# A state-space layer with a clipped scan: the first fill of a tile three tiles ahead of the scan in place of two

## The chip, the cores and the metric

The kernel runs on one core of a Trainium2 chip. The metric is the device time of one execution in microseconds. Below, TensorE is PE, VectorE is DVE, ScalarE is ACT, GpSimd is POOL and SyncE is SP in the profile's words; SPq is SP's queue of DMA issues, and PEld is TensorE's loading of weights.

## The reference

```python
xr, gate = jnp.split(x @ W_in.T, 2, axis=-1)          # x: 2 x 2048 x 512, inner width 1024
xr = xr + t_emb[:, None, :]
xc = silu(causal_conv_4_taps(xr, W_conv) + b_conv)
xn = layer_norm(xc) * ln_g + ln_b
Bm, Cm, dt = jnp.split(xn @ W_xproj.T, 3, axis=-1)     # 16 states each
dt = jnp.tanh(dt @ W_dt.T + b_dt) * 0.01
Ad = 1.0 + dt * -jnp.tanh(A_log)
Bd = Bm * jnp.minimum(norm(xn), 1.0)
def step(h, inputs):                                    # h: 16 x 1024 per batch, 2048 steps
    ad, bd, xt, ct = inputs
    h = jnp.clip(h * ad[:, :, None] + bd[:, :, None] * xt[:, None, :], -10.0, 10.0)
    return h, jnp.einsum('bd,bdh->bh', ct, h)
y = scan(step) + D * xn
return x + (y * silu(gate)) @ W_out.T
```

## The kernel before

The time axis is cut into 32 chunks of 128 steps (16 for each of the two batch rows, in turn). A chunk's clipped recurrence is turned into a scan with a lower and an upper bound that move with time: the state is first divided by the running product of the decays, and then `ks = min(max(ks, low), high)` steps along time. A chunk has 32 tiles of 128 channels x (4 states x 128 steps), so 1024 tiles in all.

A tile passes through these stations. Each is one line of the code, and each engine runs them in its own fixed program order:

- `fill` (L537), PE: four matmuls of the stacks `xs` and `ts` write the lower bound into one bank of `ps_fill`, a ring of RING = 4 banks. It waits until the tile four before it has been scanned (`since(pe, "scanned", g - RING + 1)`). Fill 0 of a chunk also waits for the DMAs that bring the chunk's stacks.
- `copy_low` (L744), ACT: copies the bank to `low` in SBUF, also a ring of four.
- `widen` (L546), PE: one matmul that adds the span between the bounds onto the same bank, which makes it the upper bound. It waits for the copy.
- `scan` (L950), DVE: `ks` from `low` and the bank.
- `weigh` (L1047), POOL: `ks` times C, into `prod`, a ring of HOLD = 4.
- `flip` (L573), PE: four transposes that add `prod` into `ps_y`, LAG = 4 tiles behind.

PE's loop makes the order of the work. For each s of 0 to 31, here called slot s, it issues

```python
widen(s + 1); fill(s + AHEAD); jobs_at(2 * s); flip(s - LAG); jobs_at(2 * s + 1)
```

with the indices of the neighbouring chunk where s + AHEAD or s - LAG leaves the chunk. ACT issues `copy_low(s + AHEAD)` at the head of slot s, and then its side work of points 2s and 2s + 1. With AHEAD = 2, slot 30 holds fill 0 of the next chunk, and the fill of slot s needs scan s - 2.

Beside this runs all other work of the layer as jobs at fixed points of the same loop, in two banks of `ps_job`: `z` (points 0 and 1), `gate` (4 to 7 and 16 to 19), `out` (21 to 25), `zT`, `dt` and `h0` (27 to 31), `xr` (32 to 39), `nb` and `mb` (40, 41), `conv` (42 to 45 and 50 to 53), `carry` (46 to 49), `xt` (55 and 58). Point 2s lies in slot s, so point 40 is in slot 20. The jobs prepare the next chunk, or the one after it. DVE, ACT and POOL have side work at the same points. Three pieces of it matter here. In slot 0 DVE takes the statistics of the next chunk (`bn_stats`, L817) and in slot 1, behind scan 2, it makes `z` (L833), for which the first `gate` matmul waits. After `h0` DVE updates the state `h1` (L886, L890) and makes `pf`, `bc` and `bnd` (L892 to L908), a block of side work in slots 15 and 16 that is followed by scans 18 to 21; behind scan 21 it multiplies the gate (L938) and makes `nbh` and `nbl` (L858, L860). From those ACT makes `bqm` (L727), which frees the bank for the first `conv` job in slot 21.

After its weigh of slot 21 POOL makes `tth` and `ttl` (L1027). SP then issues twelve transfers into `ts` (L384) and three into `xs` (L388). These complete the stack on which fill 0 of the next chunk waits.

Of the kernel before, what the change touches and what calls it, by code (L numbers as in the profile page):

```python
# [37 lines left out]
WS = 64.0  # L38
EPS = 1e-5
RING = 4  # L40
AHEAD = 2
LAG = 4
HOLD = 4

# [40 lines left out]
def build(nc, A, out, scratch, r_dram, c_dram):  # L85
    F, H = mybir.dt.float32, mybir.dt.float16
    ALU, ACT = mybir.AluOpType, mybir.ActivationFunctionType
    with ExitStack() as S:
# [125 lines left out]
        def exists(k, off):  # L214
            return not isinstance(k, int) or 0 <= k + off < STEPS
# [181 lines left out]
        def _(pe):  # L397
# [125 lines left out]
            def fill(k, p, s):  # L523

                g = TILES * k + s
                u, q = divmod(s, NQ)
                if s == 0:
                    if isinstance(k, int) and k == 0:
                        pe.wait_ge(sem["fixed_in"], N_FIXED)
                    pe.wait_ge(sem[f"xstack_in{p}"], N_XSTACK * pair(k, p, 0))  # L530
                    pe.wait_ge(sem[f"stack_in{p}"], N_STACK * pair(k, p, 0))
                    pe.wait_ge(sem[f"bound_in{p}"], N_BOUND * pair(k, p, 0))
                    pe.wait_ge(sem[f"h1_in{p}"], N_H1 * pair(k, p, 0))
                since(pe, "scanned", g - RING + 1)
                o = ps_fill[:, s % RING].rearrange("d (n t) -> d n t", n=QN)
                for jj in range(NSUB):
                    last = mm(o[:, :, SUB * jj:SUB * (jj + 1)], xs[:, p, jj, u * P:(u + 1) * P],  # L537
                              ts[:, p, jj, q * QN * SUB:(q + 1) * QN * SUB].rearrange("s (n t) -> s n t", n=QN),
                              start=(jj == 0), stop=(jj == NSUB - 1))
                last.then_inc(sem["filled"], 1)  # L540

            def widen(k, p, s):

                q = s % NQ
                pe.wait_ge(sem["low_copied"], TILES * k + s + 1)
                mm(ps_fill[:, s % RING], pick[:], spans[:, p, q * BANK:(q + 1) * BANK], start=False, stop=True,  # L546
                   skip_group_check=True).then_inc(sem["bounded"], 1)
# [29 lines left out]
            def jobs_at(k, p, point):  # L577
                for m, (first, parts, *_) in enumerate(JOBS):
                    if first <= point < first + parts:
                        job(k, p, m, point - first)  # L580

            def body(k, p):
                for s in range(TILES):
                    if s + 1 < TILES and exists(k, 0):
                        widen(k, p, s + 1)
                    elif s + 1 == TILES and exists(k, 1):
                        widen(k + 1, 1 - p, 0)
                    if s + AHEAD < TILES and exists(k, 0):
                        fill(k, p, s + AHEAD)
                    elif s + AHEAD >= TILES and exists(k, 1):  # L590
                        fill(k + 1, 1 - p, s + AHEAD - TILES)
                    jobs_at(k, p, 2 * s)
# [11 lines left out]
        def _(act):  # L604
# [136 lines left out]
            def body(k, p):  # L741
                def copy_low(k, s):
                    act.wait_ge(sem["filled"], TILES * k + s + 1)
                    copy(low[:, s % RING], ps_fill[:, s % RING]).then_inc(sem["low_copied"], 1)  # L744

                for s in range(TILES):
                    if s + AHEAD < TILES and exists(k, 0):
                        copy_low(k, s + AHEAD)
                    elif s + AHEAD >= TILES and exists(k, 1):
# [343 lines left out]
```

## Time and profile before

| | |
|---|---|
| median of 3 runs | 2358.8 us (2358.24 to 2360.06) |
| the profiled execution | 2361.14 us, span 2359.3 us |
| PE busy | 2142.5 us (91%) |
| DVE busy | 1786.4 us (76%) |
| ACT busy | 1146.0 us (49%) |
| POOL busy | 1804.2 us (76%) |
| mean granted clock of PE | 0.986 |
| DMA engines, mean busy share | 15% |
| the chain that ended last | PE 38%, DVE 16%, ACT 13%, issue 11%, SPq 10%, DMA 6%, POOL 6% |

Busy shares are means over all chunks. PE's matmuls overlap one another, so that its 91% does not mean that it works at its peak. The chain is followed back from the last instruction to what released each step; "issue" is time in which an engine waited for nothing that the profile shows. A granted clock of 1.00 is 2.4 GHz, and 0.50 is 1.2 GHz.

### The profile page before, as it was taken

The page shows a single profiled execution, that of the slowest core. Times are in us where ns is not written, and L with a number is a line of the kernel's source. Part 1 is how long each engine was busy: PE and PEld are TensorE (multiplying, and loading weights), DVE is VectorE, ACT ScalarE, POOL GpSimd, SP SyncE. Part 2 cuts the span into 40 slices and gives each one's busy share as a digit, 9 for nine tenths or more (in the row PEclk, how much of TensorE's full clock was granted, in tenths as well). Part 3 has the DMA queues.
Part 4 walks back from the last instruction along what each step waited for, and adds up shares of the span by engine and source line. Part 5 has one row for each costly group of instructions (what it writes and reads, how often), then busy time and mean ns, then how long its engine had stood idle before and what let it go on. Part 6 is the DMA issues. An engine that isn't in the chain of part 4 may idle for free.

```text
span 2359.3 us, 48234 instructions
## 1 busy us (share of the span) xinstructions
PE 2142.5 (91%) x18112; PEld 1581.7 (67%) x18112; DVE 1786.4 (76%) x2173; ACT 1146.0 (49%) x2602; POOL 1804.2 (76%) x1416
## 2 busy tenths in 40 slices
PE   4589999999999999999999999999999999999988
PEld 4466667666767666667766667666667776667755
DVE  4368877778877778877778877778877777877876
ACT  3254554454554454455455455455445455455443
POOL 3178777788777788877788877788877788887786
PEclk9799999999999999999999999999999999999989
DMA  4111111111111111111111111111111111111110
GB/s 155 47 49 42 36 44 55 57 57 39 36 44 54 57 57 40 36 44 53 57 57 41 35 44 53 57 57 41 35 44 53 57 57 43 40 40 51 52 53 14
DMA packets 77744, 117.05 MB, mean 50 GB/s; under 512 B 17925, under 2 KB 46981, under 8 KB 72901
## 3 DMA queue, kind: packets, MB, share of 16 engines
q1 hardware_dynamic: 77512, 113.98, 15.3%
q8 instruction: 144, 2.36, 0.4%
q14 instruction: 88, 0.71, 0.1%
HBM read 59.40 MB, written 9.18 MB: 29 GB/s over the span
## 4 chain that ended last, share of the span: by engine, by line
PE 38%; DVE 16%; ACT 13%; issue 11%; SPq 10%; DMA 6%; POOL 6%; POOLq 0%; DVEq 0%; ACTq 0%
PE ps_y L573 8%; SPq L384 8%; PE ps_job L442 7%; PE ps_fill L546 5%; DMA xs<-xl 5%; DVE ks L950 5%; PE ps_fill L537 4%; ACT low L744 4%; PE ps_job L454 4%; PE ps_job L483 4%; POOL prod L1047 3%; DVE h L890 2%; ACT bqm L727 2%; DVE pf L892 2%; ACT xn L642 2%
## 5 line engine op out<-in xcount | busy, mean ns | idle before, releaser
L1047 POOL TENSOR_TENSOR prod<-ks,crep 128x512 f32<-128x512 f32 x1024 | 1302.6, 1284 | 491.0 <-PE ps_y L573 364.3
L950 DVE TENSOR_TENSOR_SCAN ks<-low,ps_fill 128x512 f32<-128x512 f32 x1024 | 1228.7, 1211 | 438.4 <-PE ps_fill L546 427.7
L744 ACT COPY low<-ps_fill 128x512 f32<-128x512 f32 x1024 | 598.0, 584 | 747.8 <-PE ps_fill L537 747.7
L573 PE MATMUL ps_y<-c_sb,prod 128*128 128x128 f32 x4096 | 620.5, 274 | 0.6 <-POOL prod L1047 0.6
L573 PEld LDWEIGHTS ps_y<-c_sb,prod 128*128 128x128 f32 x4096 | 472.1, 142 | 107.1 <-issue 49.4
L546 PE MATMUL ps_fill<-spans,pick 128*128 128x512 f16 x1024 | 394.3, 385 | 75.9 <-ACT low L744 74.0
L537 PEld LDWEIGHTS ps_fill<-ts,xs 128*128 128x128 f16 x4096 | 314.4, 98 | 174.8 <-issue 33.5
L537 PE MATMUL ps_fill<-ts,xs 128*128 128x128 f16 x4096 | 398.3, 220 | 23.3 <-DMA xs<-xl 11.0
L454 PE MATMUL ps_job<-xr,diag 128*128 128x128 f32 x2048 | 277.5, 280 | 47.3 <-ACT bqm L727 31.4
L454 PEld LDWEIGHTS ps_job<-xr,diag 128*128 128x128 f32 x2048 | 248.9, 192 | 56.6 <-issue 56.6
L546 PEld LDWEIGHTS ps_fill<-spans,pick 128*128 128x128 f16 x1024 | 101.5, 99 | 214.6 <-ACT low L744 173.8
L437 PE MATMUL ps_job<-x,w_in 128*128 128x128 f16 x3072 | 212.6, 220 | 31.6 <-DVE h L886 13.8
L442 PE MATMUL ps_job<-w_in,x 128*128 128x512 f16 x768 | 209.6, 382 | 10.0 <-DVE z L833 10.0
L437 PEld LDWEIGHTS ps_job<-x,w_in 128*128 128x128 f16 x3072 | 187.6, 98 | 38.3 <-issue 36.9
L483 PE MATMUL ps_job<-w_out,yT 128*128 128x512 f16 x768 | 191.2, 379 | 1.5 <-DVE yT L925 1.5
L483 PEld LDWEIGHTS ps_job<-w_out,yT 128*128 128x128 f16 x768 | 72.5, 98 | 56.5 <-DVE yT L925 1.7
L442 PEld LDWEIGHTS ps_job<-w_in,x 128*128 128x128 f16 x768 | 69.4, 98 | 48.0 <-issue 16.8
L1003 POOL TENSOR_TENSOR xn<-xn,row_b 128x1024 f32<-128x1024 f32 x32 | 75.4, 2357 | 2.5
L1001 POOL TENSOR_TENSOR xn<-xn,row_g 128x1024 f32<-128x1024 f32 x32 | 75.2, 2351 | 1.6 <-ACT xn L642 1.6
L1021 POOL TENSOR_TENSOR xc<-xn,row_d 128x1024 f32<-128x1024 f32 x32 | 75.4, 2355 | 0.0
L654 ACT ACTIVATE gate<-ps_job 128x512 f32<-128x512 f32 x64 | 38.2, 597 | 74.0 <-PE ps_job L442 74.0
L706 ACT ACTIVATE xr<-ps_job,conv_b 128x128 f32<-128x128 f32 x256 | 73.0, 369 | 2.1
(125 smaller groups left out, 2280.3 us busy)
## 6 DMA issues: line engine op xcount, KB each, us to landing
crep<-c_dram SPq DMA_DIRECT2D x32, 1024.0 KB, 5.3
xs<-xh SPq DMA_DIRECT2D x256, 62.0 KB
xs<-xl SPq DMA_DIRECT2D x224, 64.0 KB
xf<-in_xT SPq DMA_DIRECT2D x32, 256.0 KB, 5.1
res<-in_x SPq DMA_DIRECT2D x32, 256.0 KB, 5.1
out_dram<-res SPq DMA_DIRECT2D x32, 256.0 KB, 8.1
ts<-tth SPq DMA_DIRECT2D x128, 32.0 KB
ts<-tth SPq DMA_DIRECT2D x128, 31.0 KB
```

Source lines behind the costliest of these rows:

```text
L384: sp.dma_start(ts[r + lead:r + SUB, pn, jj], half[a + lead:a + SUB].rearrange("s n t -> s (n t)")).then_inc(stack, 16)
L437: last = mm(ps[:, e * P:(e + 1) * P], w_in[:, a, c, d:d + P], x16[:, q, b, c, :], start=(c == n == 0), stop=(c == CB - 1 and n == 2))
L442: last = mm(ps, x16[:, q, a, c, :], w_in[:, b, c, DI + i * BANK:DI + (i + 1) * BANK], start=(c == n == 0), stop=(c == CB - 1 and n == 2))
L454: last = mm(ps[:, e * P:(e + 1) * P], diag[:, tap, d, :], xr[:, q, d, tap:tap + P], start=(tap == 0), stop=(tap == TAPS - 1))
L483: last = mm(ps, yT[:, a, c, :], w_out[:, b, c, :], start=(c == n == 0), stop=(c == DB - 1 and n == 2))
L537: last = mm(o[:, :, SUB * jj:SUB * (jj + 1)], xs[:, p, jj, u * P:(u + 1) * P], ts[:, p, jj, q * QN * SUB:(q + 1) * QN * SUB].rearrange("s ...
L546: mm(ps_fill[:, s % RING], pick[:], spans[:, p, q * BANK:(q + 1) * BANK], start=False, stop=True, skip_group_check=True).then_inc(sem["bou ...
L573: last = mm(ps_y[:, u // 4, cut], prod[:, s % HOLD, e, :], ident, start=False, stop=(u % 4 == 3 and q == 3 and e == QN - 1), is_transpose= ...
L744: copy(low[:, s % RING], ps_fill[:, s % RING]).then_inc(sem["low_copied"], 1)
L950: nc.vector.tensor_tensor_scan(ks[:, u % 2, QN * q:QN * (q + 1)].rearrange("d n t -> d (n t)"), low[:, s % RING], ps_fill[:, s % RING], 0. ...
L1003: tt(xn[:, q], xn[:, q], row_b[:], ALU.add).then_inc(sem["xn_done"], 1)
L1047: tt(prod[:, i % HOLD], ks[:, u % 2, part], crep[:, p, part], ALU.mult).then_inc(sem["weighed"], 1)
```

## The change

The constant AHEAD is 3 in place of 2. PE's slot s issues the fill of tile s + 3, and ACT copies that tile in the same slot. Fill 0 of the next chunk stands in slot 29. The rings keep four banks, so the fill of slot s waits for scan s - 1 in place of scan s - 2. Nothing else is different: the same instructions run, in another order on PE and ACT.

```diff
 RING = 4
-AHEAD = 2
+AHEAD = 3
 LAG = 4
 HOLD = 4
```

## Rows read from the trace of the kernel before

Times are from the span's start. In rows of the timeline: start, us, engine, line, what is written and read, count, and in brackets the idle time before it and what ended it.

**Rows 1.** Waits of PE from 120 to 2260 us: total us, times, longest.

```profile
PE ps_fill L546 <- ACT low L744: 64.4, 186, 2.1
PE ps_job L454 <- ACT bqm L727: 30.0, 30, 1.9
...
PE ps_job L454 <- DVE xl L918: 8.9, 30, 0.3
...
PE ps_fill L537 <- DMA xs<-xl: 4.2, 16, 0.5
```

**Rows 2.** The chain that ended last, the last transfers before a boundary: start, us, what.

```profile
1019.28 0.58 SPq L388
...
1019.91 5.10 DMA xs<-xl
```

**Rows 3.** Timeline of PE around one chunk boundary, slots 29 to 31, and `gate` in slot 2.

```profile
1023.26 0.39 PE L546 MATMUL ps_fill<-spans,pick 128*128 128x512 f16 x1 [0.23 <-ACT low L744]
1023.49 0.39 PE L537 MATMUL ps_fill<-ts,xs 128*128 128x128 f16 x4
1023.71 0.60 PE L446 MATMUL ps_job<-c_sb,xr 128*128 128x128 f32 x4
1024.16 0.60 PE L573 MATMUL ps_y<-c_sb,prod 128*128 128x128 f32 x4
1024.59 0.38 PE L546 MATMUL ps_fill<-spans,pick 128*128 128x512 f16 x1
1025.10 0.38 PE L537 MATMUL ps_fill<-ts,xs 128*128 128x128 f16 x4
...
1026.16 0.39 PE L546 MATMUL ps_fill<-spans,pick 128*128 128x512 f16 x1 [0.23 <-ACT low L744]
...
1032.20 0.81 PE L442 MATMUL ps_job<-w_in,x 128*128 128x512 f16 x3 [0.21 <-DVE z L833]
```

**Rows 4.** Waits of PE from 1004 to 1025.3 us, slots 21 to 30.

```profile
PE ps_fill L546 <- ACT low L744: 1.3, 3, 0.6
```

**Rows 5.** Timeline of DVE: scans 18 to 21; scans 0 and 1, and the statistics behind them.

```profile
998.07 4.53 DVE L950 TENSOR_TENSOR_SCAN ks<-low,ps_fill 128x512 f32<-128x512 f32 x4
...
1026.59 2.51 DVE L950 TENSOR_TENSOR_SCAN ks<-low,ps_fill 128x512 f32<-128x512 f32 x2 [0.36 <-PE ps_fill L546]
1029.02 0.67 DVE L817 BATCH_NORM_STATS2 st<-xc 128x6 f32<-128x512 f32 x1
```

**Rows 6.** Timeline of PE: the fill of slot 19, and the widen that opens slot 20.

```profile
998.44 0.39 PE L537 MATMUL ps_fill<-ts,xs 128*128 128x128 f16 x4
...
1000.45 0.38 PE L546 MATMUL ps_fill<-spans,pick 128*128 128x512 f16 x1
```

**Rows 7.** Waits of PE from 1025.3 to 1070 us, slots 30 to 20.

```profile
PE ps_fill L546 <- ACT low L744: 0.7, 3, 0.2
```

**Rows 8.** Timelines of POOL (behind slot 5) and of DVE (slot 15).

```profile
1038.20 3.90 POOL L1047 TENSOR_TENSOR prod<-ks,crep 128x512 f32<-128x512 f32 x3 [1.17 <-PE ps_y L573]
...
1058.25 0.15 DVE L849 TENSOR_TENSOR first_decay<-ad,p_end 16x1 f32<-16x1 f32 x1 [0.51 <-ACT ad L688]
```

**Rows 9.** Stretches: length; PE, PEld, DVE, ACT, POOL busy; granted clock, DMA share, GB/s.

```profile
438.00:446.00 8.00, 6.11 (x51) 5.17 (x50) 4.38 (x7) 2.83 (x11) 6.11 (x6) 1.00 0.35 146
...
2255.00:2263.20 8.20, 6.27 (x44) 3.54 (x42) 7.78 (x9) 3.96 (x8) 8.20 (x7) 1.00 0.07 25
2263.30:2270.00 6.70, 5.94 (x19) 3.27 (x20) 6.67 (x13) 1.17 (x2) 4.33 (x4) 0.50 0.36 104
...
2291.30:2294.30 3.00, 3.00 (x18) 2.28 (x19) 1.16 (x1) 1.17 (x2) 1.27 (x1) 0.56 0.00 0
```

**Rows 10.** Timeline of PE in those stretches.

```profile
441.70 1.13 PE L454 MATMUL ps_job<-xr,diag 128*128 128x128 f32 x8 [1.89 <-ACT bqm L727]
...
2263.25 0.61 PE L546 MATMUL ps_fill<-spans,pick 128*128 128x512 f16 x1 [1.74 <-ACT low L744]
...
2264.96 0.61 PE L546 MATMUL ps_fill<-spans,pick 128*128 128x512 f16 x1
```

## The prediction

> **What bounds the kernel now.** I read the waits first. TensorE is busy 91% of the span, and its largest wait is `widen` for the copy that ScalarE makes of the tile (L546 on L744): 64.4 us between 120 and 2260 us, in 186 places [rows 1]. That is the wait an earlier fill should remove. But in the same stretch TensorE also waits 30.0 us in the first `conv` job for `bqm`, and at 16 of 31 chunk boundaries a little for the DMA of the next chunk's stack, 4.2 us together.
>
> The chain of waits says why the last one matters [rows 2]. GpSimd finishes `ttl` in slot 21; only then does SyncE issue twelve `ts` and three `xs` transfers, the last at 1019.91, which lands 5.10 us later, at 1025.01. TensorE's timeline shows fill 0 of the next chunk at 1025.10, and `widen(31)` in front of it at 1024.59 [rows 3]. Without a wait the fill stands 0.23 behind its widen (1023.26 to 1023.49), so it waited 0.28 us. So the chunk is as long as the loop stack transfer, fill 0, TensorE's slots up to the `h0` job, VectorE's block on `h1` and `pf`, `bqm`, `conv`, `ttl`, transfers. The reader is to see that TensorE has only 0.28 us of slack against that loop.
>
> **Slot 29.** The first fill of the next chunk moves from slot 30 to slot 29, where TensorE now issues fill 31 at 1023.49. It needs the same stack, which the change doesn't hasten. Between slot 21 and here TensorE waits three times for the copy, 1.3 us as shown [rows 4]; these waits vanish, since the copy now has a slot more. Each costs TensorE more than it shows, because a group of matmuls otherwise starts before the last one's end: after a flip 0.43 later (1024.16 to 1024.59), where the row lasts 0.60. That is 1.3 + 3 x 0.16 = 1.8 us, of which I take 1.4, as the `conv` jobs also wait for VectorE there (8.9 us in 30 places, [rows 1]). It is no gain: TensorE merely comes to the stack sooner, at 1023.49 - 1.4 = 1022.1, plus the 0.37 of slot 19 below 1022.5, and waits until 1025.10 + 0.37 = 1025.47: 3.0 us, 2.8 of it seen as idle.
>
> What is queued behind that fill is late next: the `xt` transposes (1023.71 to 1024.16, 0.45), flip 25 (0.43), and only then `widen(31)`. With T for the start of fill 0, widen(31) now stands at T - 0.51; after the change at T + 0.22 + 0.45 + 0.43 = T + 1.10, and scan 31 0.43 later, at T + 1.53 (as widen at 1026.16 and scan at 1026.59 [rows 3, 5]). VectorE had been fed until then; now scans 31, 0 and 1 follow back to back at 1.13 us each (four in 4.53) [rows 5], and `bn_stats` starts at T + 1.53 + 3 x 1.13 = T + 4.9. Before, it started at 1029.02 = T + 3.92. From there to `z` VectorE runs without a pause, and `gate` already waits 0.21 for it (1032.20) [rows 3]. So `gate` is **1.0 us later** in every chunk. TensorE's own work would allow it sooner; the bounds are 0.5, if half of it is slack on VectorE, and 1.6, the whole shift of widen(31) from T - 0.51 to T + 1.10.
>
> **Slot 19.** Fill 22 now needs scan 18 in place of scan 17. VectorE has just done its block on `h1`, `pf`, `bc` and `bnd`: scan 18 starts at 998.07 and ends by 999.29, while TensorE issues slot 19's fill at 998.44 [rows 6]. That is a new stall of 0.85 us here, and it goes on as follows: fill at 999.35, 2.01 us of unchanged work to widen(21) (998.44 to 1000.45), so 1001.36, and scan 21 at 1001.79. VectorE would have reached it at 1001.42 (998.07 + 3.35). Scan 21, the gating behind it, `nbh`, `bqm`, the conv job and thus `ttl` are **0.37 us later**. Bounds: 0, if the 30 waits for `bqm` of 1.0 us swallow it, and 0.85. In no other slot of this chunk but the next one, which moves with slot 19, did scan s-1 end after the fill of slot s.
>
> **What comes back.** Between the boundary and slot 16 three waits of 0.7 us shown, 0.7 + 3 x 0.17 = 1.2 us of cost, vanish as well [rows 7]. Two lie in the slots next to the boundary, where VectorE is now the limit, as just counted (they are in the 1.0). The third, 0.4, and some tenths too small to be listed shorten TensorE's way to `dt` and `h0`; VectorE sits idle 0.51 us there for `ad`, and beyond that it is held by a run of GpSimd which begins after the flip of slot 5 (1038.20) and is not touched [rows 8]. I take **-0.5 us**; bounds 0 and -1.2.
>
> Sum without TensorE's clock: 1.0 + 0.37 - 0.5 = +0.87 us a chunk, times 31 boundaries +27 us.
>
> **TensorE's clock.** The stall of slot 29 lies among the lightest slots, with no side job but `xt`. Before 2263.25 TensorE sat idle for 1.74 us in such a stretch (busy 6.27 of 8.20 us), and for the next 6.7 us the granted clock was 0.50, its level of 1.2 GHz [rows 9, 10]. An idle time of 1.89 us before 441.70, between heavy jobs, did not lower it (1.00, 2.4 GHz, over 438 to 446). The new stall is 2.8 us, between light slots: it is nearer to the first. I take it that the clock falls at some 26 of 31 boundaries, an estimate from these two cases. Its price: at half clock a light slot takes 1.71 us (2263.25 to 2264.96) against 0.22 + 0.43 + 0.22 = 0.87. From the landing to widen(1) TensorE needs 1.10 + 2 x 0.87 = 2.84 at full clock and about 2.2 + 2 x 1.71 = 5.6 at half. VectorE covers 0.5 of that. If the half clock lasts past all of it, as those 6.7 us, the price is 2.2 us; if for some 3 us (0.56 over 2291.30 to 2294.30, behind the one long stall for a stack), 1.2. I take 1.6: 26 x 1.6 = **+42 us**. Bounds 0 and 31 x 2.2 = 68.
>
> The Trainium skill, "TensorE: Matmul & The Clock Gate" (HAM oscillation — how this bites in real kernels), tells of a kernel that waits for a DMA between short bursts of matmuls and runs cold in each burst; by that every boundary is hit, and the sum is 27 + 50. The same section's rule of thumb for a gap that is harmless would let this stall pass, and the sum is 27; the row at 2263.25 speaks against it. Both are weighed as cases below.
>
> Total on the profiled execution's own time of 2361.1 (span 2359.3): 2430. The median of the runs is 2.3 us lower, which gives 2428. I put it at 2425, as slack that I overlooked would rather shorten it.
>
> **The rivals.**
> *The clock stays up.* The stall is one piece, and the slots around it do carry matmuls; the gap of 1.89 us passed. Then 2358.8 + 27 = 2386, with bounds of 2368 and 2400 (a sum of 0.3 and 1.35 a chunk). Chance 0.24.
> *Faster: the stack is in time.* If something on the way (scan, `bqm`, GpSimd's order) lets the transfers go 1.4 us or more sooner a chunk, slot 29 costs nothing and the removed waits reach the end: 64.4 us shown, so 2359 - 64 = 2295. For it speaks that the wait for the stack is only 0.28 us now; against it, that fill 0 follows the landing within 0.1 us, that fifteen issues of 0.6 us [rows 2] and a landing of 5.1 us are untouched, and that scan 21 becomes later. It decides from a landing before 1023.9 in the boundary of rows 3. Chance 0.09. The Trainium skill, "Perfetto Trace Analysis" (Optimizing Tensor Performance, Matmuls), says that matmul groups should rotate through banks so that one's evacuation overlaps the next one's matmuls; that is this case, with the 64.4 us as its price.
> *No change.* Slot 19's 0.37 is swallowed by the wait for `bqm`, slot 29 costs 0.5, the way back gives 0.5 and the clock stays: 2359, within 5. Chance 0.05.
> *Worse.* The half clock lasts long everywhere, and the later `z` and GpSimd's run add up: 2455 to 2480. Chance 0.06.
> The forecast's case, 2400 to 2455, keeps 0.56.
>
> The range reaches from 2368 (lower end of the second case) to 2455 and leaves out the faster case, no change and the worst, 0.20 together. A measurement of this kernel tells 0.2%, 5 us, from no change: faster 0.09, same 0.05, slower 0.86.
>
> **What the profile after would show.** L546 waits for ScalarE's copy nearly gone; fill 0 (L537) waiting for the DMA `xs<-xl` about 2.8 us at each boundary, some 85 us in all; 31 waits of L537 for scans L950 of 0.3 to 1.3 us, in slot 19; the wait of `gate` for `z` grown by up to 0.8; TensorE's granted clock below 1.00 around the boundaries, its mean some 0.96 in place of 0.99. I am wrong if fill 0 waits for less than 1 us, if the clock stays at 1.00 (then 2386), or if slot 19's stall moves `ttl`.

## The result, and the profile after

The changed kernel takes 2406.3 us (median of 4 runs, 2403.26 to 2418.65) against 2359.4 us for the kernel before on the same chip. The ratio is 1.0209, with a 95% interval of 1.0172 to 1.0246: slower by 47 us, clear of the noise. The prediction said 2425, with a range of 2368 to 2455. The profiled execution took 2403.26 us, with a span of 2401.3 and a mean granted clock of TensorE of 0.982 (0.986 before). The other three had 0.973, 0.982 and 0.979, and the slowest is the one with the lowest clock.

Waits of TensorE after, from 120 to 2300 us, as total us, times and longest:

```profile
PE ps_fill L537 <- DMA xs<-xl: 97.7, 30, 3.5
PE ps_fill L537 <- DVE ks L950: 39.0, 30, 1.5
PE ps_job L437 <- POOL x L1015: 30.7, 30, 1.1
PE ps_job L442 <- DVE z L833: 18.8, 30, 0.7
PE ps_job L454 <- DVE xl L918: 10.6, 30, 0.4
...
PE ps_fill L546 <- ACT low L744: 0.2, 1, 0.2
```

The wait that the change is about, `widen` for ScalarE's copy, went from 64.4 us [rows 1] to 0.2. Four others stand in its place: fill 0 for the stack, 3.3 us at every boundary; the fill of slot 19 for scan 18, 1.3 us in every chunk; the `xr` job for GpSimd's low half of x, 1.0 us; and `gate` for `z`, 0.6 us. The wait for `bqm`, 30.0 us before, is gone.

The timeline of TensorE after, in slots 19 and 20, and around the next boundary, slots 29 to 30 and `gate`:

```profile
1159.16 0.40 PE L537 MATMUL ps_fill<-ts,xs 128*128 128x128 f16 x4 [1.29 <-DVE ks L950]
...
1161.18 0.38 PE L546 MATMUL ps_fill<-spans,pick 128*128 128x512 f16 x1
...
1181.74 0.38 PE L546 MATMUL ps_fill<-spans,pick 128*128 128x512 f16 x1
1185.36 0.38 PE L537 MATMUL ps_fill<-ts,xs 128*128 128x128 f16 x4 [3.23 <-DMA xs<-xl]
1185.58 0.60 PE L446 MATMUL ps_job<-c_sb,xr 128*128 128x128 f32 x4
1186.02 0.60 PE L573 MATMUL ps_y<-c_sb,prod 128*128 128x128 f32 x4
1186.45 0.38 PE L546 MATMUL ps_fill<-spans,pick 128*128 128x512 f16 x1
...
1193.41 0.81 PE L442 MATMUL ps_job<-w_in,x 128*128 128x512 f16 x3 [0.67 <-DVE z L833]
```

VectorE's timeline in the same chunk (`bc`, scans 18 to 20, scan 21; then scans 31, 0 and 1, and the statistics):

```profile
1155.74 1.36 DVE L900 TENSOR_TENSOR bc<-zT,pf 16x128 f32<-16x128 f32 x1
...
1157.90 3.42 DVE L950 TENSOR_TENSOR_SCAN ks<-low,ps_fill 128x512 f32<-128x512 f32 x3
1161.59 1.22 DVE L950 TENSOR_TENSOR_SCAN ks<-low,ps_fill 128x512 f32<-128x512 f32 x1 [0.27 <-PE ps_fill L546]
...
1186.87 3.44 DVE L950 TENSOR_TENSOR_SCAN ks<-low,ps_fill 128x512 f32<-128x512 f32 x3 [3.26 <-PE ps_fill L546]
1190.23 0.67 DVE L817 BATCH_NORM_STATS2 st<-xc 128x6 f32<-128x512 f32 x1
```

With T the start of fill 0 (1185.36), widen(31) stands at T + 1.09, scan 31 at T + 1.51, the statistics at T + 4.87 and `gate` at T + 8.05. Before they stood at T - 0.51, about T - 0.1, T + 3.92 and T + 7.10 [rows 3, 5]. From scan 18 to scan 21 it is 3.69 us, where it was 3.35, and VectorE now idles 0.27 us there for `widen`.

The chunk, counted from fill 0 to the next fill 0 in the timeline, had a median of 70.35 us before and has 71.68 now (chunks 2 to 29). From medians over these chunks, events after minus events before, each counted from T of its chunk:

| event | later by, us |
|---|---|
| `gate` starts | 0.96 |
| GpSimd ends its low half of x | 0.98 |
| VectorE starts the clip of `h1` (L890) | 0.24 |
| scan 18 starts | 0.86 |
| scan 21 starts | 1.20 |
| `ttl` is done | 1.25 |
| next fill 0 | 1.34 |

The clip's row needs a word more. Before, the clip starts at T + 37.07 in 14 of these 28 chunks and at T + 38.03 in the other 14, and the median lies between. Now it starts at T + 37.8 in nearly all.

The clock did not fall at most boundaries. In the profiled execution it fell at four of the 30 between 150 and 2300 us. This is the first of them, TensorE's timeline and then the stretch (length, busy times of PE, PEld, DVE, ACT and POOL, granted clock, DMA share, GB/s):

```profile
895.94 0.38 PE L537 MATMUL ps_fill<-ts,xs 128*128 128x128 f16 x4 [3.18 <-DMA xs<-xl]
...
897.25 0.58 PE L537 MATMUL ps_fill<-ts,xs 128*128 128x128 f16 x4
...
898.48 0.63 PE L546 MATMUL ps_fill<-spans,pick 128*128 128x512 f16 x1
...
900.19 0.63 PE L546 MATMUL ps_fill<-spans,pick 128*128 128x512 f16 x1
```

```profile
897.30:900.70 3.40, 3.40 (x20) 2.72 (x19) 2.44 (x2) 1.42 (x4) 2.70 (x3) 0.50 0.02 5
```

After a stall of 3.18 us four matmuls of a fill last 0.58 and not 0.39, and a light slot takes 1.71 us (898.48 to 900.19): 1.2 GHz in place of 2.4. The four chunks with a fall are 72.9 to 74.0 us long, 1.2 to 2.3 us above the others.

### The profile page after: what moved, and what is told of

The parts are those of the page before. It is cut to its first block, busy times and chain, and to the rows that moved or that the text cites. A ratio compares the mean times of both kernels' runs of the same rounds, so it can differ in the third digit from the quotient of the medians.

```text
span 2401.3 us, 48234 instructions
## 1 busy us (share of the span) xinstructions
PE 2115.8 (88%) x18112; PEld 1608.5 (67%) x18112; DVE 1790.2 (75%) x2173; ACT 1143.7 (48%) x2602; POOL 1808.3 (75%) x1416
## 4 chain that ended last, share of the span: by engine, by line
PE 39%; issue 14%; DVE 13%; POOL 13%; SPq 12%; DMA 7%; ACT 1%; DVEq 0%; POOLq 0%; ACTq 0%
SPq L384 10%; PE ps_y L573 9%; POOL prod L1047 8%; DMA xs<-xl 7%; PE ps_job L442 6%; DVE ks L950 6%; PE ps_job L437 5%; PE ps_fill L537 4%; PE ps_fill L546 4%; PE ps_y L553 3%; PE ps_job L454 2%; PE ps_y L559 2%; SPq L388 2%; POOL ttl L1027 1%; POOL tth L1027 1%
## 5 line engine op out<-in xcount | busy, mean ns | idle before, releaser
L842 DVE TENSOR_TENSOR zm<-z,zm 1x32 f16<-1x32 f32 x32 | 48.0, 1500 | 47.9 <-ACT zm L671 47.9
```

## The experiments

All times are medians of runs beside runs of the kernel before on the same chip; the ratios are to that. In the first five edits, and wherever both steps are undone, a table FILLS says which tiles a slot fills, in PE's and in ACT's loop alike (tiles from 32 on belong to the next chunk):

```diff
+FILLS = {s: [s + AHEAD] for s in range(32)}
 # in PE's loop; ACT's has copy_low in the same places
-                    if s + AHEAD < TILES and exists(k, 0):
-                        fill(k, p, s + AHEAD)
...
+                    for t in FILLS[s]:
+                        if t < TILES and exists(k, 0):
+                            fill(k, p, t)
+                        elif t >= TILES and exists(k, 1):
+                            fill(k + 1, 1 - p, t - TILES)
```

### Each step alone, on the kernel before

```diff
 AHEAD = 2
+FILLS.update({29: [31, 32], 30: []})   # fill 0 one slot early
```

> The kernel before with one step alone: fill 0 of the next chunk directly behind fill 31 in slot 29, all else with the lead of two. Theory A: TensorE comes to it at 1023.7 of the trace of before, waits 1.4 us, and widen(31), xt and flip 25 come behind it: gate 0.8 to 1.0 us late, 2359 + 28 = 2387, few falls of the clock as the stall is short. Rival B (the loss needs the longer lead everywhere): within 5 us of 2359.

2392.0 us, ratio 1.0119 (1.0104 to 1.0135), which is +28 us, as theory A said. TensorE's timeline at the boundary:

```profile
1175.73 0.39 PE L539 MATMUL ps_fill<-ts,xs 128*128 128x128 f16 x4
1177.31 0.38 PE L539 MATMUL ps_fill<-ts,xs 128*128 128x128 f16 x4 [1.19 <-issue]
...
1178.41 0.38 PE L548 MATMUL ps_fill<-spans,pick 128*128 128x512 f16 x1
```

The stall is 1.2 us, and widen(31) comes at T + 1.10. `gate` is 0.96 us later than before (median). The events of the table behind it keep these 0.96 us up to the next fill 0, at 0.98 (the clip in each of its two places). The waits for the copy are still there, so nothing is given back.

```diff
 AHEAD = 2
+FILLS.update({19: [21, 22], 20: []})   # fill 22 one slot early
```

> The kernel before with the other step alone: fill 22 one slot early, in slot 19 (slot 20 has none). Theory A: it waits for scan 18 some 1.2 us, and scan 21 with all behind it is 0.35 us later: 2359 + 11 = 2370. Rival C (the wait only takes the place of the wait for bqm): 2359. If both this and the fill 0 step are as said, their sum is 2398, and the remaining 8 us are clock falls and what the other slots do.

2372.8 us, ratio 1.0046 (1.0033 to 1.0060), which is +11 us. TensorE's fill 22, and VectorE's scan 21:

```profile
1142.95 0.40 PE L539 MATMUL ps_fill<-ts,xs 128*128 128x128 f16 x4 [0.50 <-DVE ks L954]
```

```profile
1145.38 1.22 DVE L954 TENSOR_TENSOR_SCAN ks<-low,ps_fill 128x512 f32<-128x512 f32 x1 [0.27 <-PE ps_fill L548]
```

Scan 21 is 0.36 us later than before in the median, `ttl` 0.39 and the next fill 0 0.40. The wait for `bqm` shrinks from 30.0 to 9.9 us, and that does not help: TensorE was not early enough there for the wait to be its own loss. The two steps together make 39 us. In the period it is 0.98 + 0.40 = 1.38 us.

### Each step undone, on the changed kernel

```diff
 AHEAD = 3
+FILLS.update({29: [], 30: [32, 33], 31: [34]})   # the boundary back
```

> Lead of three tiles everywhere, but the next chunk's fill 0 goes back to slot 30 (fills 0 and 1 there, fill 2 in slot 31). Theory A (the stack lands when it lands; what hurts is that xt, flip 25 and widen(31) are queued behind fill 0, which makes VectorE 1.0 us late each chunk): the wait for the stack shrinks from 3.2 us to under 1.5 us of idle time as TensorE still comes early, gate is no longer late, and the period falls by some 1.0 us, so about 2406 - 31 = 2375, and slot 19's stall of 1.3 us stays. Rival B (a lead of three is bad for the ring as such, fills wait for scans everywhere): less than a third comes back, above 2396.

2395.0 us, ratio 1.0138 (1.0124 to 1.0152): 11 us better than the changed kernel by the medians and 17 by the ratios, where theory A said 31. The granted clock is 0.964. TensorE's timeline and the stretch:

```profile
1181.57 0.61 PE L539 MATMUL ps_fill<-ts,xs 128*128 128x128 f16 x8 [2.19 <-issue]
...
1182.63 0.61 PE L548 MATMUL ps_fill<-spans,pick 128*128 128x512 f16 x1
...
1184.31 0.63 PE L548 MATMUL ps_fill<-spans,pick 128*128 128x512 f16 x1
```

```profile
1182.30:1185.70 3.40, 3.40 (x20) 2.54 (x19) 1.94 (x2) 1.64 (x4) 2.31 (x2) 0.51 0.03 5
```

The stall is shorter than in the changed kernel, 2.2 us and not 3.2, but the clock falls behind it at all of the boundaries, and `gate` is late by 0.92 us. That the clock is the reason is shown further down, by the kernel with both steps undone and the clock held up, where `gate` stands at T + 6.92, and not T + 7.10 as before or T + 8.02 as here. So this run says nothing against the queue behind fill 0. It says that the length of the stall alone does not decide over the clock.

```diff
 AHEAD = 3
+FILLS.update({19: [], 20: [22], 21: [23, 24]})   # slot 19 back
```

> Lead of three, but tile 22 is filled in slot 20 and tiles 23 and 24 in slot 21. Theory A: the 1.3 us stall of slot 19 is gone, the way from scan 18 to scan 21 is 0.34 us shorter again, and 0.34 x 31 = 11 us come back: 2395. Rival B (the slot 19 stall of 1.3 us is paid in full, being the sum of 39 us that the waits show): 2406 - 39 = 2367. Rival C (the stall only takes the place of the wait for bqm): 2406, no change.

2423.0 us, ratio 1.0256 (1.0240 to 1.0272), with a clock of 0.965: slower, where all three theories said faster or the same. The slot itself does as theory A said, scan 21 coming no later than scan 18 does (both 2.09 us after their place before). But `gate` is 2.20 us late, for the clock falls at most boundaries. In the nine chunks without a fall the period is 71.1 to 71.5 us, with a median of 71.3 where the changed kernel has 71.7, which is the 0.34 of theory A.

```diff
 AHEAD = 3
+FILLS.update({29: [], 30: [32, 33], 31: [34],
+              19: [], 20: [22], 21: [23, 24]})   # both back
```

> Lead of three in slots 0 to 18 and 22 to 28 only; both steps undone. Theory A: what is left of the change are the vanished waits for the copy in slots 7 and 12 and ahead of the boundary; before the h0 job they give VectorE 0.4 to 0.7 us, of which its collisions with GpSimd take back some: 0 to -0.5 us a chunk against the kernel before, 2345 to 2360. Rival D (the long lead in those slots has a cost of its own): above 2365.

2383.5 us, ratio 1.0088 (1.0067 to 1.0109), with a clock of 0.965. It misses theory A's 2345 to 2360 and looks like rival D. But its chunks are of two sorts: 70.0 to 70.3 us in those without a fall of the clock, 71 to 74.6 in the others.

### The clock held up

Three of the next four edits fill the stall with matmuls whose results nobody uses, so that TensorE is not idle.

```diff
 # changed kernel, slot 29, ahead of fill 0
+                            bank_free(pe, k, 21)
+                            for _ in range(13):
+                                mm(ps_job[:, 1], pick[:], w_in[:, 0, 0, 0:BANK], start=True, stop=True)
                         fill(k + 1, 1 - p, s + AHEAD - TILES)
```

> The changed kernel, with 13 more matmuls of 512 columns (2.8 us) into an unused bank in slot 29 ahead of fill 0, inside the stall; their results are overwritten and not used. Theory A (some boundaries lose TensorE's clock in the stall, 2.1 to 2.5 us each, and their number differs from run to run): no period above 72.5 us is left, the granted clock is 1.00 from 150 to 2300 us, and the time is 2396 to 2400 with a spread below 3 us. Rival (the spread between runs has another cause): 2403 to 2419 as before. If the extra matmuls don't fit the stall they add up to 0.3 us a boundary, 9 us.

2396.3 us (2395.35 to 2397.90), ratio 1.0135 (1.0112 to 1.0158). TensorE's timeline at the boundary:

```profile
1178.20 2.97 PE L594 MATMUL ps_job<-w_in,pick 128*128 128x512 f16 x13
1181.73 0.38 PE L537 MATMUL ps_fill<-ts,xs 128*128 128x128 f16 x4 [0.56 <-issue]
```

No fall is left between 150 and 2300 us, the longest of those chunks is 71.9 us, and the spread between runs is 2.6 us where it was 15.4. So the falls made the spread. They cost the changed kernel 1.0209 - 1.0135 = 0.7% in the median, some 10 us by the medians and 17 by the ratios (a rough size, as the two intervals nearly meet), and only some 6 us in the execution that was profiled. What remains, 1.35% or 32 us, is the order of the work.

```diff
 # changed kernel, slot 29: fill 0 behind xt and flip 25
-                    elif s + AHEAD >= TILES and exists(k, 1):
+                    elif s + AHEAD > TILES and exists(k, 1):
                         fill(k + 1, 1 - p, s + AHEAD - TILES)
...
                     jobs_at(k, p, 2 * s + 1)
+                    if s + AHEAD == TILES and exists(k, 1):
+                        fill(k + 1, 1 - p, 0)
```

> The changed kernel, with fill 0 in slot 29 still, but behind xt and flip 25. Theory A (what counts is what is queued behind the waiting fill): TensorE waits 0.9 us less, widen(31) comes at T + 0.22 in place of T + 1.10, VectorE's statistics 0.88 us sooner: 2406 - 27 = 2379. Rival (the landing alone counts, not the order around it): 2406.

2398.6 us, ratio 1.0145 (1.0121 to 1.0168), clock 0.967. Most of the gain did not come (8 us by the medians, 15 by the ratios, of the 27), and the clock fell at 25 of the 30 boundaries between 150 and 2300 us. The same edit with ten unused matmuls ahead of fill 0:

> The changed kernel with fill 0 behind xt and flip 25 in slot 29, and 10 more matmuls of 512 columns (2.15 us) into an unused bank ahead of it. Theory A (xt and flip 25 behind the waiting fill cost 0.88 us a boundary, which the earlier run hid by falls of the clock): no fall, period 71.65 - 0.88 = 70.8, time 2396 - 27 = 2370. Rival (the order around the fill does not matter): 2396, as with the stall filled and the order unchanged.

2368.0 us, ratio 1.0022 (1.0012 to 1.0032). TensorE's timeline:

```profile
1165.41 2.32 PE L603 MATMUL ps_job<-w_in,pick 128*128 128x512 f16 x10
1167.94 0.38 PE L537 MATMUL ps_fill<-ts,xs 128*128 128x128 f16 x4 [0.20 <-issue]
1168.16 0.38 PE L546 MATMUL ps_fill<-spans,pick 128*128 128x512 f16 x1
```

widen(31) is at T + 0.22, `gate` 0.88 us sooner than in the changed kernel, and the period 70.74, where it is 71.62 with the stall filled and the order unchanged. The ratios differ by 1.0135 - 1.0022 = 1.13%, which is 27 us, the number expected. The stack comes as long after `ttl` in both (fill 0 starts 14.8 us behind it). So what stands behind the waiting instruction is the price, and not the wait. With both steps undone and nine unused matmuls (FILLS as above for both back):

> Lead of three in slots 0 to 18 and 22 to 28 alone, with 9 more matmuls of 512 columns (1.9 us) into an unused bank ahead of fill 0 in slot 30, whose results are not used. Theory A (the 21 us by which the kernel without both steps is slower than the one before are clock falls alone): no fall, every period 70.0 to 70.4, and 2350 to 2360 against a kernel before at 2360, so same. Rival D (the long lead has a cost of its own): periods of 71 us with the clock up, 2375 or more.

2349.1 us (2347.20 to 2349.38), ratio 0.9938 (0.9923 to 0.9953): 15 us faster than the kernel before. The waits of TensorE from 120 to 2260 us, and the boundary:

```profile
PE ps_job L456 <- ACT bqm L734: 36.2, 30, 1.4
PE ps_job L439 <- POOL x L1023: 30.9, 30, 1.7
PE ps_job L444 <- DVE z L841: 13.3, 30, 0.4
...
PE ps_fill L539 <- issue: 6.1, 23, 0.5
...
PE ps_fill L548 <- ACT low L751: 2.2, 4, 1.6
```

```profile
1158.26 2.11 PE L597 MATMUL ps_job<-w_in,pick 128*128 128x512 f16 x9
1160.67 0.61 PE L539 MATMUL ps_fill<-ts,xs 128*128 128x128 f16 x8 [0.31 <-issue]
```

The period has a median of 70.15 us and keeps within 70.0 and 70.4, where the kernel before also had chunks of 70.6 to 71.8. Rival D falls. The long lead costs nothing in the other slots, and the 1.5% between this run and the one without the matmuls are falls of the clock: the chunks of that run without a fall have a median of 70.2 us, so the unused matmuls seem to do nothing else. The kernel before was not run with unused matmuls in its boundary. But its profiled execution has no fall between 150 and 2250 us either, and its span is 2359.3 us against 2347.6 here. So some 12 of the 15 us are the longer lead, and not falls of the clock.

### A sooner stack

The last three transfers of the stack come from ScalarE's queue and no longer behind SyncE's twelve: first at point 54, then at point 51.

```diff
 # ACT, side work
+                if point == 51 and exists(k, 1):        # first run: point 54
+                    act.wait_ge(sem["carry_taken"], 2 * (k + 2))
+                    for jj in range(1, NSUB):
+                        act.dma_start(xs[3 * SUB:P, 1 - p, jj], cc[SUB * jj:SUB * jj + SUB]
+                                      ).then_inc(sem[f"stack_in{1 - p}"], 16)
 ...
 # SP's loop no longer waits for the carry and issues them
-                    for jj in range(1, NSUB):
-                        sp.dma_start(xs[3 * SUB:P, pn, jj], cc[SUB * jj:SUB * jj + SUB]).then_inc(stack, 16)
```

> The changed kernel, with the last three transfers of the stack issued from ScalarE's queue at point 54, beside SyncE's twelve. Theory A (the stack's landing closes the loop): it lands up to 1.8 us sooner (three issues of 0.6 us less in SyncE's row), the wait at fill 0 shrinks from 3.2 us by as much, and the period by 1 to 1.8 us: 2350 to 2375. Rival (TensorE or VectorE is the limit anyway and the wait for the stack is slack): 2400 or more.

2501.1 us, ratio 1.0577 (1.0552 to 1.0602). At point 54 ScalarE is later than SyncE would have been. The last issue ends 5.1 us before fill 0, and fill 0 comes 16.6 us behind `ttl` where it was 14.8. The stack is 1.7 us later, the stall longer, and the clock falls everywhere, for 6.8 us at a time at many boundaries. This was meant to be sooner and became later, so it tests the theory from the other side only.

> The changed kernel, with the last three transfers of the stack issued by ScalarE at point 51, directly behind the carry, and no longer behind SyncE's twelve. Theory A (the landing closes the loop): the stack lands 1.6 to 1.8 us sooner behind ttl, the wait at fill 0 shrinks from 3.2 to about 1.5 us, the period goes from 71.65 to about 70.0, and the time to 2345 to 2360. Rival (the stack is not what the period hangs on): 2395 or more.

2439.6 us, ratio 1.0321 (1.0301 to 1.0341), clock 0.962. The queue of ScalarE, of SyncE, and TensorE's fill 0:

```profile
1182.52 2.20 ACTq L732 DMA_DIRECT2D xs<-xl  x3
```

```profile
1183.75 1.15 SPq L384 DMA_DIRECT2D ts<-tth  x1
```

```profile
1191.48 0.58 PE L534 MATMUL ps_fill<-ts,xs 128*128 128x128 f16 x4 [3.03 <-DMA xs<-xl]
```

The issues do end sooner, both queues side by side, but fill 0 still comes 14.7 us behind `ttl`, 0.2 less than in the changed kernel. The issue of the last transfer into `ts` ends 6.5 us before fill 0, in the changed kernel 6.7. So the three `xs` transfers were not what the stack waited for, and my reading of rows 2, that a row of issues of 0.6 us each closes with their landing, was too simple. The edit did not bring the sooner stack that its test needed. The loss (33 us by the medians, 26 by the ratios) is falls: the periods are 71.4 to 71.6 us without one, 0.2 less than in the changed kernel, and 72.8 to 74.0 with one. Counted from `ttl`, the row of issues now ends 8.2 us behind it and not 10.1.

Why the stack lands only 0.2 us sooner for that can be read from the transfers. Of the twelve into `ts` four have 32 rows of 1 KB, and eight have 31, as the profile's list of issues says. Below are these rows, and two stretches of the changed kernel shortly before fill 0 at 1185.36 (columns as above: the granted clock, the DMA share and GB/s stand last).

```profile
ts<-tth SPq DMA_DIRECT2D x128, 32.0 KB
ts<-tth SPq DMA_DIRECT2D x128, 31.0 KB
ts<-ttl SPq DMA_DIRECT2D x128, 31.0 KB
```

```profile
1182.00:1184.00 2.00, 0.12 (x1) 0.00 (x0) 1.61 (x2) 0.57 (x2) 1.27 (x2) 1.00 0.82 260
1184.20:1185.30 1.10, 0.00 (x0) 0.00 (x0) 0.00 (x0) 0.00 (x0) 0.00 (x0) 1.00 0.07 22
```

The DMA share goes from 0.82 to 0.07, about one of the 16 engines, and 0.07 it is at the end with the three transfers moved too. Packets of 1 KB are under way without a pause from 1.3 to 13.5 us behind `ttl`, 0.047 us each (medians over chunks 2 to 29). The 8 x 31 packets of the transfers with 31 rows alone make 11.7 us of that. So the stack seems to wait for one DMA engine that carries the rows of these eight transfers one by one, while the others have finished. With the `xs` transfers moved, the last packet of 1 KB ends at 13.95 us, later than the 13.5 and not sooner. This is read from the traces. No edit split these transfers otherwise.

> Lead of three in slots 0 to 18 and 22 to 28 alone, fill 0 in slot 30, and the last three transfers from ScalarE at point 51. Theory A: with both steps undone TensorE has 2.2 us to spare at the stack, of which an earlier landing gives back 1.7; the stall that is left (about 0.5 us) does not lower the clock. Period 70.25 - 1.7 = 68.6, time 2300 to 2320, faster than the kernel before. Rival (without the wait for the stack another engine holds the chunk at its old length): 2350 to 2362.

2368.2 us over 12 runs (2352.84 to 2374.14), ratio 1.0011 (0.9994 to 1.0029), clock 0.969 to 0.981. The forecast of 2300 to 2320 fails for the same reason, fill 0 coming 14.7 us behind `ttl` here too. The rival's number is near, but what holds the chunk is still the stack. Its runs differ with the clock: 2352.8 us at 0.981, 2374.1 at 0.969.

## Why the prediction was right

**Slot 29.** Predicted: 3.0 us of waiting, widen(31) at T + 1.10, the statistics at T + 4.9, `gate` 1.0 us late. Measured: 3.4 us (3.23 seen as idle), T + 1.09, T + 4.87 and 0.96. The step alone gave 28 us, and taking `xt` and flip 25 out from behind the fill gave 27 back. Shown by experiment. That TensorE waits 0.4 us longer than I said comes from the 1.4 us that I took for the vanished waits ahead of it; the 1.8 first worked out was right (the fill stood 1.61 us ahead of T before, and comes 3.40 ahead of it now).

**Slot 19.** Predicted: 0.37 us a chunk. Measured: 0.34 in the changed kernel, 0.36 (0.40 up to the next fill 0) and 11 us for the step alone. Shown. The wait for `bqm` shrank and took up none of it. The last of the prediction's signs of being wrong, that slot 19's stall moves `ttl`, contradicts its own sum, which has `ttl` 0.37 us later; it came 0.39 later by the step alone.

**What comes back.** This term was mis-sized: predicted -0.5 us, measured -0.10 at scan 18 (0.86 against 0.96 at `gate`). The first half is right and larger than I said: VectorE starts its clip of `h1` 0.72 us sooner against `gate`, as a mean over the two places that it had before. Then it loses 0.62 of it again ahead of scan 18. Of that, 0.5 us is one instruction, `bc` (L900), whose mean went from 0.84 to 1.35 us. It lasts either 0.27 or about 1.37 us (once 2.0). Here are VectorE's `bc` and GpSimd's row of weighs in a chunk before, where it is short, and GpSimd's row in the changed kernel's chunk shown above, where it is long:

```profile
997.00 0.27 DVE L900 TENSOR_TENSOR bc<-zT,pf 16x128 f32<-16x128 f32 x1
```

```profile
990.25 6.74 POOL L1047 TENSOR_TENSOR prod<-ks,crep 128x512 f32<-128x512 f32 x5
```

```profile
1150.22 6.74 POOL L1047 TENSOR_TENSOR prod<-ks,crep 128x512 f32<-128x512 f32 x5
```

Before, GpSimd ended its fifth weigh at 996.99 and `bc` started at 997.00. After, `bc` starts at 1155.74, GpSimd ends at 1156.96, and `bc` at 1157.10. In all 31 long cases of the changed kernel it ends 0.14 to 0.15 us behind GpSimd's weigh. It is long in 16 of 32 chunks before and in 31 of 32 after. So a VectorE that comes sooner meets the weigh that it used to miss. The kernel before shows the same within itself: where the clip starts at T + 37.07 `bc` is long each time, and where it starts at T + 38.03 it is short each time. Scan 18 starts at T + 43.22 in the one case and at T + 43.35 in the other (medians), so that a start 0.96 us sooner gains 0.13. The Trainium skill, "SBUF — State Buffer" (SBUF: two separate sides), says that VectorE with two inputs in SBUF and GpSimd lock a shared pair of ports against each other for a whole instruction; the trace agrees, with 1.37 against 0.27 us. This is read from the traces and was not tested by an edit of its own. The kernel with both steps undone has 31 long cases too, and is still the fastest.

**The clock.** This is the step that failed, a term of the sum that was mis-sized: "the clock falls at some 26 of 31 boundaries". In the profiled execution it was four of 30, and the mean granted clock 0.982 where I said some 0.96. Its price was right: 1.2 to 2.3 us for each, where I took 1.6 with bounds of 1.2 and 2.2. So the term is some 6 us there and 10 to 17 in the median, and not 42. I judged by the length of the stall and by what lay around it. The experiments show both to be too little: stalls of 2.2 us lowered the clock at every boundary of one kernel (the step at the boundary undone), stalls of 3.2 us at 4 of 30 in the changed one, and the changed kernel took 2403 us in one run and 2419 in another. That idle time at the boundary is the cause is shown, since filling it removed every fall between 150 and 2250 us, in three kernels, and the spread. At which boundary it falls was not settled. My case of a clock that stays up gave 2386 and the case with falls 2425; the measured 2406 lies between them, as both the clock and the base were off: the base is 1.27 us a chunk in the median with the clock held up, and not 0.87: 39 us by that, 32 by the ratio, in place of 27. The two steps alone add up to 1.38 a chunk, so 0.11 came back. The two errors have opposite signs, the clock's term 25 to 36 us too high and the rest 5 to 12 too low. That 2425 lies within 19 us of the measured time is in part luck.

The Trainium skill, "TensorE: Matmul & The Clock Gate" (HAM oscillation — how this bites in real kernels), has a rule of thumb for the idle time of TensorE that does no harm, which I had set against my forecast. A gap of 2.2 us passes by that rule, and these runs differ: it was harmless at none of the 30 boundaries of one of them. Its account of a kernel that waits for a DMA and runs cold behind it fits that run and not the changed kernel.

**The rivals.** The stack is not in time: 97.7 us of waiting for it. No change and faster fall with that. (For the faster case I asked for transfers 1.4 us sooner and for a landing before 1023.9, which is 1.1; neither came.) The worst case fell too: the clock stayed up at most boundaries. What the faster case wanted exists, though. It is the long lead in the slots where it costs nothing, with the clock held up, and it is worth 12 to 15 us and not 64, since a wait of TensorE counts only where TensorE sets the chunk.

## What to carry to other kernels

A fill that runs further ahead moves every wait that stands in front of it, and at the seam between two chunks that wait is for data that come no sooner. Look at what is queued behind it in program order: here 0.9 us of work behind a stalled fill cost 27 us, and putting that work first gave all of it back. Lengthen the lead only in the slots where its two conditions (bank free, input there) are already met, and compare variants whose TensorE stalls by two or three microseconds with the granted clock beside the time, as the clock can hide a gain of 1% or fake a loss of 1.5%. Before hastening a group of transfers, find out which of them lands last: three that were issued sooner here brought 0.2 us of the 1.6 to 1.8 hoped for.

## What the runs showed of the hardware that I had not expected

- Unused matmuls in a stall made a kernel faster by 1.5% (ratio 1.0088 without, 0.9938 with), by keeping TensorE's clock at 2.4 GHz.
- A stall of 2.2 us was followed by half clock at every boundary of one kernel, and a stall of 3.2 us at 4 of 30 boundaries of another.
- A VectorE instruction on 16 x 128 elements lasts 0.27 us or 1.37 us, depending on whether GpSimd is in the middle of one of its own.
- With three transfers moved to another queue the last issue ended 1.9 us sooner, and the stack landed 0.2 us sooner. In the last 1.1 us before it landed the DMA share was 0.07, about one engine of 16, with them moved or not.
- In a row of transfers of 1 KB rows, the 8 x 31 packets of those with 31 rows ran at 0.047 us each in what looks like one engine's row: packets of 1 KB were under way without a pause for 12.2 us, of which these make 11.7.
